# Projection of three gated blocks in fp32 by quarters of the array, in place of an fp16 split

**Profile.** How to read it: one execution, slowest core, us unless ns; L and a number is a source line. 1 busy time by engine, 2 the same in 40 slices (tenths; PEclk the granted TensorE clock), 3 DMA queues, 4 the chain that set the end, 5 groups by cost and what they waited for, 6 DMA issues and landing times.

```text
span 323.4 us, 5716 instructions
## 1 busy us (share of the span) xinstructions
PE 260.7 (81%) x1862; PEld 207.5 (64%) x1862; DVE 265.9 (82%) x594; ACT 184.3 (57%) x330; POOL 206.1 (64%) x253
## 2 busy tenths in 40 slices
PE   2889788899967987778899377979769977889980
PEld 1768554599955774445899277954258844459870
DVE  1589988969999899999999985368986988887993
ACT  2508888668433387866664253135453868859430
POOL 1322689998394407995995960089944078997096
PEclk9979999999997999999999859999996999999995
DMA  7400000000000000000000000000000000000024
GB/s 245 189 0 3 1 2 0 3 0 2 0 1 2 0 0 2 0 3 0 2 1 2 0 0 0 2 2 0 0 2 0 0 3 0 2 0 2 1 99 162
DMA packets 2761, 5.93 MB, mean 18 GB/s; under 512 B 304, under 2 KB 432, under 8 KB 2736
## 3 DMA queue, kind: packets, MB, share of 16 engines
q1 hardware_dynamic: 2448, 4.93, 4.2%
q10 hardware_dynamic: 288, 0.68, 0.7%
HBM read 3.51 MB, written 2.10 MB: 17 GB/s over the span
## 4 chain that ended last, share of the span: by engine, by line
DVE 37%; PE 24%; POOL 17%; ACT 9%; issue 8%; DMA 2%; POOLq 1%; ACTq 1%; DVEq 0%; SPq 0%
DVE ab L738 4%; DVE strip_raw L720 4%; DVE part_sums L784 4%; ACT gates L513 4%; PE ps L951 4%; POOL ab L412 3%; PE ps L939 3%; PE ps L1006 3%; PE ps L1129 2%; DVE sums L699 2%; DVE stats L654 2%; PE ps L1046 2%; POOL strip_raw L452 2%; POOL centred L267 2%; DMA x<-x_grid 2%
## 5 line engine op out<-in xcount | busy, mean ns | idle before, releaser
L1006 PE MATMUL ps<-w_high,square 128*128 128x320 f16 x192 | 53.9, 300 | 12.9 <-DVE ab L738 11.2
L513 ACT ACTIVATE gates<-ps,undo 128x384 f32<-128x384 f32 x96 | 52.8, 582 | 17.8 <-PE ps L1007 17.1
L738 DVE TENSOR_TENSOR ab<-ps,gates 128x256 f32<-128x256 f32 x96 | 52.5, 601 | 8.9 <-ACT gates L513 8.3
L1007 PE MATMUL ps<-w_low,square 128*128 128x320 f16 x192 | 53.6, 299 | 0.0
L412 POOL TENSOR_TENSOR ab<-gates,rstd x22 | 28.1, 1308 | 18.5 <-DVEq L820 18.5
L1006 PEld LDWEIGHTS ps<-w_high,square 128*128 128x128 f16 x192 | 18.6, 97 | 31.1 <-DVE ab L738 19.4
L939 PE MATMUL ps<-params,x 128*128 128x128 f32 x96 | 20.1, 375 | 16.0 <-POOL x L417 5.0
L399 POOL TENSOR_TENSOR gate_const<-gates,c_out 128x512 f32<-128x512 f32 x22 | 30.4, 1380 | 2.7
L400 POOL TENSOR_TENSOR x<-x,gate_const 128x512 f32<-128x512 f32 x22 | 29.1, 1323 | 1.7
L951 PE MATMUL ps<-params 128*128 128x256 f32 x104 | 30.0, 435 | 0.0
L939 PEld LDWEIGHTS ps<-params,x 128*128 128x128 f32 x96 | 15.8, 194 | 19.5 <-DVE x L843 6.6
(11 more groups left out here) (162 smaller groups left out, 659.2 us busy)
## 6 DMA issues: line engine op xcount, KB each, us to landing
x<-x_grid SPq DMA_DIRECT2D x8, 256.0 KB, 6.4
x_new_grid<-x SPq DMA_DIRECT2D x8, 256.0 KB, 2.2
params<-params_dram SPq DMA_DIRECT2D x1, 713.0 KB, 7.8
params<-params_dram ACTq DMA_DIRECT2D x1, 598.5 KB, 6.2
params<-params_dram ACTq DMA_DIRECT2D x1, 64.0 KB, 4.0
```

Of the source, the lines that this page charges most:

```text
L513: act.activation(dst, src[:, :, :, 0:GATES], ACT.Sigmoid, scale=undo[n][:, 0:1]).then_inc(s["gated"], 1)
L738: dve.tensor_tensor(dst, lin, gate, ALU.mult).then_inc(s["operands"], 1)
L1006: pe.matmul(out, rows, w_high[:, :], start=True, stop=False)
L1007: last = pe.matmul(out, rows, w_low[:, :], start=False, stop=True)
```

**Old kernel.**

| | before |
|---|---|
| time, median of 3 runs | 324.08 us (324.04 to 324.57) |
| profiled execution: time, span | 325.32 us, 323.4 us |
| TensorE matmul busy | 260.7 us (81%), 1862 instructions |
| VectorE busy | 265.9 us (82%), 594 |
| ScalarE busy | 184.3 us (57%), 330 |
| GpSimd busy | 206.1 us (64%), 253 |
| chain that ended last | VectorE 37%, TensorE 24%, GpSimd 17%, ScalarE 9% |

**Reference program.**

```python
x = x + L0(_gn(x)); x = x + L1(_gn(x)); x = x + L2_conv(_gn(x)); x = x + L3(_gn(x))

def L3(x, ...):                                       # L0 has biases, L1 a mask on p
    xn = layer_norm(x)                                # over the 32 channels
    g_in = sigmoid(xn @ w_g_in.T)                     # 64 columns
    p = (xn @ w_p_in.T) * g_in                        # 64 columns
    a, b = p[..., :32], p[..., 32:]
    t = einsum('bikd,bjkd->bijd', a, b)               # 128 x 128 x 128 for each channel
    g_out = sigmoid(xn @ w_g_out.T)                   # 32 columns
    return g_out * (layer_norm(t) @ w_p_out.T)
```

**Change tried.** The projection is done in fp32. z is no longer split: four rows of 32 channels (128 columns) are transposed at once, so that each row's channels lie in 32 of the 128 partitions, and each row is multiplied by its own matmul of 32 partitions by the 160 folded weight columns, of which a copy lies in each quarter of the partitions. Centring writes the rows of a group in a changed order, so that a set takes its four rows from two strips and two quarters, in two banks. Copies out of PSUM add 1.0 to the transposed values, which brings in the biases that are folded into the weights (before, the fp16 scaling constant did). Gates are stored by sets of four rows with the row innermost, and the operands are written with the four rows of a set side by side. The scale operands that undid the fp16 scaling, the fp16 weights and the search for the largest weight are gone. The first chunk of positions has two groups in place of three, and group 0 is scaled out of PSUM.

```diff
-CHUNKS = ((0, 3), (3, 5), (5, 8))
+CHUNKS = ((0, 2), (2, 5), (5, 8))
 POOL_SCALED = {0: (3, 4, 5, 6, 7), 1: (5, 6, 7), 3: (3, 4, 5, 6, 7)}
-STACK_VECTOR = {0: (1, 3, 4, 6, 7), 1: (1, 3, 5, 7), 3: (1, 3, 4, 6, 7)}
+Z_VECTOR = (0, 1, 2, 4, 6)
...
+        def gate_set(t):
+
+            return gates[:, t * SET_ROWS * GATES:(t + 1) * SET_ROWS * GATES]
 
         def gate_out(g):
-            return by_row(gates[:, g * RPG * GATES:(g + 1) * RPG * GATES], GATES)[:, :, 2 * CH:GATES]
+
+            sets = gates[:, g * RPG * GATES:(g + 1) * RPG * GATES].rearrange("p (t n r) -> p t r n", r=SET_ROWS, n=GATES)
+            return sets[:, :, :, 2 * CH:GATES]
+
+        def by_set(t):
+
+            return t.rearrange("p (t r c) -> p t r c", r=SET_ROWS, c=CH)
...
-                def high(g):
-                    wait_scaled(act, n, g)
-                    act.activation(piece(g, 0), by_row(group(centred, g)), ACT.Copy, bias=Z_SCALE).then_inc(s["high"], 1)
-
-
                 def gate(t):
                     act.wait_ge(s["projected"], t + 1)
-                    if t == 0:
-                        act.wait_ge(weights_split, TRIANGLES.index(n) + 1)
-                    src = ps[:, set_bank(t):set_bank(t) + 2, 0:FOLDED].rearrange("p b (r n) -> p b r n", r=2)
-                    dst = gates[:, t * SET_ROWS * GATES:(t + 1) * SET_ROWS * GATES]
-                    dst = dst.rearrange("p (b r n) -> p b r n", b=2, r=2)
-                    act.activation(dst, src[:, :, :, 0:GATES], ACT.Sigmoid, scale=undo[n][:, 0:1]).then_inc(s["gated"], 1)
-
-
-                def keep_stack(g):
-                    if g not in STACK_VECTOR[n]:
-                        act.wait_ge(s["stacked"], g + 1)
-                        act.activation(stacks[:, g * 2 * BANK:(g + 1) * 2 * BANK], stack_bank(g), ACT.Copy)\
-                           .then_inc(s["stack_kept"], 1)
-
-                centre_and_square(0, 6)
-                high(0)
-                high(1)
-                centre_and_square(6, GROUPS)
+                    src = ps[:, set_bank(t):set_bank(t) + 2, 0:2 * PROJ].rearrange("p b (k n) -> p n k b", n=PROJ)
+                    dst = gate_set(t).rearrange("p (n k b) -> p n k b", k=2, b=2)
+                    act.activation(dst, src[:, 0:GATES, :, :], ACT.Sigmoid).then_inc(s["gated"], 1)
+
+
+                def keep_z(g):
+                    if g not in Z_VECTOR:
+                        act.wait_ge(s["z_turned"], g + 1)
+                        act.activation(group(z_strips, g), z_bank(g), ACT.Copy, bias=1.0).then_inc(s["z_kept"], 1)
+
+                act.wait_ge(s["centred"], 1)
+                act.activation(group(square, 0), ps[:, 0, :], ACT.Square).then_inc(s["squared"], 1)
+                centre_and_square(1, GROUPS)
                 if n == 0:
                     act.wait_ge(params_loaded[2], 16)
                     unfold(1)
-                keep_stack(0)
+                keep_z(0)
                 for g in range(GROUPS):
-                    if g + 2 < GROUPS:
-                        high(g + 2)
                     gate(SPS * g)
                     if g + 1 < GROUPS:
-                        keep_stack(g + 1)
+                        keep_z(g + 1)
                     for t in range(SPS * g + 1, SPS * (g + 1)):
                         gate(t)
...
                 with pool.Fori(GATE_VECTOR[n], GROUPS) as g:
                     gate = gates[:, bass.ds(g * RPG * GATES, RPG * GATES)]
-                    gate = gate.rearrange("p (r n) -> p r n", n=GATES)[:, :, 2 * CH:GATES]
-                    r = rstd[:, bass.ds(g * RPG, RPG)].unsqueeze(2).to_broadcast([128, RPG, CH])
-                    out = group(gate_rstd, g).rearrange("p (r c) -> p r c", c=CH)
-                    pool.tensor_tensor(out, gate, r, ALU.mult).then_inc(s["gate_scaled"], 1)
+                    gate = gate.rearrange("p (t n r) -> p t r n", r=SET_ROWS, n=GATES)[:, :, :, 2 * CH:GATES]
+                    r = rstd[:, bass.ds(g * RPG, RPG)].rearrange("p (t r) -> p t r", r=SET_ROWS)
+                    r = r.unsqueeze(3).to_broadcast([128, SPS, SET_ROWS, CH])
+                    pool.tensor_tensor(by_set(group(gate_rstd, g)), gate, r, ALU.mult).then_inc(s["gate_scaled"], 1)
...
-                        last = act.activation(kept, src, f, scale=undo[n][:, 1:2])
+                        last = act.activation(kept, src, f)
...
-            row_max, bound, factor = (w_range[:, i:i + 1] for i in range(3))
-
-            def weight_range(n):
-                dve.wait_ge(weights_kept, TRIANGLES.index(n) + 1)
-                dve.tensor_reduce(row_max, w_folded[:, :], AX.X, ALU.max)
-                link(dve.tensor_reduce(bound, w_folded[:, :], AX.X, ALU.min))
-                dve.scalar_tensor_tensor(row_max, bound, -1.0, row_max, ALU.mult, ALU.max).then_inc(range_ready, 1)
-
-            def split_weights(n):
-                i = TRIANGLES.index(n)
-                dve.wait_ge(range_summed, i + 1)
-                dve.tensor_scalar(bound, ps[:, range_bank[n], RANGE_AT:RANGE_AT + 1], TINY, None, ALU.max)\
-                   .then_inc(range_kept, 1)
-                dve.wait_ge(range_kept, i + 1)
-                link(dve.reciprocal(factor, bound))
-                link(dve.tensor_scalar(factor, factor, W_SCALE, None, ALU.mult))
-                dve.tensor_scalar(undo[n][:, 0:1], bound, 1.0 / (W_SCALE * Z_SCALE), None, ALU.mult)
-                link(dve.tensor_scalar(w_high[:, :], w_folded[:, :], factor, None, ALU.mult))
-                dve.tensor_tensor(undo[n][:, 1:2], undo[n][:, 0:1], undo[n][:, 0:1], ALU.mult)
-                dve.scalar_tensor_tensor(w_low[:, :], w_folded[:, :], factor, w_high[:, :], ALU.mult, ALU.subtract)\
-                   .then_inc(weights_split, 1)
...
                     at = slice(CHUNKS[k][0] * RPG, CHUNKS[k][1] * RPG)
-                    link(dve.tensor_scalar(var[:, at], sums[:, at], Z_SCALE ** -2 / CH, Z_SCALE ** -2 * EPS, ALU.mult, ALU.add))
...
-                    scale_group(dve, g).then_inc(s["scaled"], 1)
-
-                def low(g):
-                    dve.wait_ge(s["high"], g + 1)
-                    dve.scalar_tensor_tensor(piece(g, 1), by_row(group(centred, g)), Z_SCALE, piece(g, 0),
-                                             ALU.add, ALU.subtract).then_inc(s["low"], 1)
-
-
-                def keep_stack(g):
-                    if g in STACK_VECTOR[n]:
-                        dve.wait_ge(s["stacked"], g + 1)
-                        dve.tensor_copy(stacks[:, g * 2 * BANK:(g + 1) * 2 * BANK], stack_bank(g))\
-                           .then_inc(s["stack_kept_vector"], 1)
+                    if g == 0:
+                        r = rstd[:, 0:RPG].unsqueeze(2).to_broadcast([128, RPG, CH])
+                        dve.tensor_tensor(by_row(group(centred, 0)), by_row(ps[:, 0, :]), r, ALU.mult).then_inc(s["scaled"], 1)
+                    else:
+                        scale_group(dve, g).then_inc(s["scaled"], 1)
+
+                def keep_z(g):
+                    if g in Z_VECTOR:
+                        dve.wait_ge(s["z_turned"], g + 1)
+                        dve.tensor_scalar(group(z_strips, g), z_bank(g), 1.0, None, ALU.add).then_inc(s["z_kept_vector"], 1)
 
 
                 def operands(t):
                     dve.wait_ge(s["gated"], t + 1)
-                    lin = ps[:, set_bank(t):set_bank(t) + 2, 0:FOLDED].rearrange("p b (r n) -> p b r n", r=2)[:, :, :, GATES:PROJ]
-                    rows = gates[:, t * SET_ROWS * GATES:(t + 1) * SET_ROWS * GATES]
-                    gate = rows.rearrange("p (b r n) -> p b r n", b=2, r=2)[:, :, :, 0:2 * CH]
-                    dst = ab[:, :].rearrange("p (c r) -> p r c", r=SIDE)[:, t * SET_ROWS:(t + 1) * SET_ROWS, :]
-                    dst = dst.rearrange("p (b r) c -> p b r c", b=2)
-                    dve.tensor_tensor(dst, lin, gate, ALU.mult).then_inc(s["operands"], 1)
+                    lin = ps[:, set_bank(t):set_bank(t) + 2, 0:2 * PROJ].rearrange("p b (k n) -> p n k b", n=PROJ)
+                    gate = gate_set(t).rearrange("p (n k b) -> p n k b", k=2, b=2)[:, 0:2 * CH, :, :]
+                    dst = ab[:, :].rearrange("p (c r) -> p c r", r=SIDE)[:, :, t * SET_ROWS:(t + 1) * SET_ROWS]
+                    dst = dst.rearrange("p c (k b) -> p c k b", b=2)
+                    dve.tensor_tensor(dst, lin[:, GATES:PROJ, :, :], gate, ALU.mult).then_inc(s["operands"], 1)
 
                 position_sums(0)
                 position_norm(0)
                 scale(0)
                 scale(1)
-                low(0)
                 position_sums(1)
                 position_norm(1)
-                low(1)
+                keep_z(0)
+                keep_z(1)
                 scale(2)
                 position_sums(2)
                 position_norm(2)
                 for g in range(GROUPS):
-                    if g + 1 < GROUPS:
-                        keep_stack(g + 1)
                     operands(SPS * g)
+                    operands(SPS * g + 1)
```

(148 more changed lines are left out.)

25 lines of the change are left out of this document (1 added, 24 removed).

**Outcome.** Change in run time: +10.8%.

| | before | after |
|---|---|---|
| median of 4 executions | 324.32 us (324.04 to 326.1) | 359.92 us (359.33 to 360.4) |
| span and mean granted clock, profiled execution | 323.4 us, 0.952 | 357.5 us, 0.781 |

The ratio is 1.108 (95% interval 1.104 to 1.113): slower by 35.6 us, where 16 us less had been forecast.

A forecast was written before the change was run, and what follows sets the result against it. No engine alone was taken to set the projection's pace: TensorE 0.56, ScalarE 0.58, VectorE 0.60 us a set. Terms 5 + 2 + 4 + 3 + 2 + 4 - 3 - 1 = 16 us off 324 gave 308 us, range 296 to 338.

The forecast's parts named there:

- The step that failed: Projection stages: a set's four fp32 matmuls take 0.58 us if two quarters work at once, about the pace before.
- The overlap of quarters: Projection: quarter matmuls run concurrently; if not, 0.57 us more for each of 96 sets, about 350 us; slower had 0.23.
- The projection at full clock: Projection stages: without the fp16 split, 5 us off layer 1 and 1 us off each other stage.
- The starts: The three starts, high and low halves before the first turn: without the fp16 split, 4 us off.
- GpSimd's output scaling: Output stages: GpSimd reads gates one element in four, so its scaling slows; 3 us added.
- The product copies: Copies of the product out of PSUM lose their scale operand: 48 copies by 0.09 us, 4 us off.
- The weight split in layer 0: Layer 0's output stage: weight splitting goes, 1.42 us for w_low on the chain and its small neighbours; 3 us off.
- the one beside the convolution: Before the convolution: the same weight splitting goes, 2 us off.
- The fp32 transposes: Projection: four fp32 transposes a group at 0.23 us cost 0.92 us; 1 us added to the total for them.

**Why the prediction was wrong.**

**The main cause.** The forecast was 308 us and the kernel took 359.92 us, 35.6 more than before. TensorE's granted clock was 0.50 (1.2 GHz) in all three projections, where it had been 1.00 in the kernel before. In the changed kernel each set of four rows is projected by four fp32 matmuls on 32 of the array's 128 rows (quarters). The projections took 107.2 us instead of 82.9, and the product stretches that begin at that clock 5.3 us more. With nothing changed but ten unread full-height matmuls in TensorE's idle time ahead of the fourth set, the two executions whose clock held (0.95 in the mean, as before) took 323.5 us, 36.4 us less, and the two that lost part of it 343 and 345 us. So the clock accounts for the loss; and with the clock held the change gains nothing, since the kernel before took 324.07 us beside it.

**The step that failed.** The prediction took the rate of the new matmuls, 0.58 us for a set, from rows at full clock, and had no term for the clock. It fails in two ways. First, TensorE has an idle stretch of 5.6 us after three sets, since VectorE waits 3.14 us for GpSimd's reciprocal deviations and then sums three groups; the clock goes from 1.00 to 0.50 in it. With that stretch filled, both traced executions came through it at 1.00 in all three layers. Second, matmuls on 32 rows don't win it back: TensorE was busy 34.27 of 34.30 us behind the gap and stayed at 0.50. With the same matmuls on all 128 rows the clock was lost in a gap of 3.49 us and back at 1.00 a few us later, and one full-height matmul ahead of each set kept it at 1.00 through all three projections. Quarters that start at 1.00 don't secure it either: with the idle stretch filled it fell in the midst of a projection in some layers and held in others. The Trainium skill, "TensorE: Matmul & The Clock Gate", Part 1, says that the default state of the array's clock is throttled and that activity releases it. By that rule a TensorE that is busy without a pause would come back to full clock, and the 34.27 us at 0.50 differ; the measurement decides. Why quarters hold the clock at one time and not at another stays open.

**The overlap of quarters: right, and named as the risk in vain.** The prediction gave 0.58 us a set if two quarters work at once, and named as its only way to be slower that they don't overlap, about 350 us. They do: at full clock twenty-four records took 1.36 us on 32 rows and 3.53 us on 128, and at full clock a set occupied 56.3/96 = 0.59 us with TensorE's idle stretch filled. The Trainium skill, "TensorE: Matmul & The Clock Gate", Part 3, says that matmuls in distinct row tiles of the array run at once, and the traces agree, with 2.6 to one. That 0.59 meets 0.58 so closely is in part luck: in a dense run a set took 1.36/3 = 0.45 us, and a set alone 0.81. The total near 350 us came about by another road.

**The projection at full clock.** The prediction took 7 us off it in all. In the execution with the clock held it is 9.0 us shorter than before, 73.9 instead of 82.9: 1.8, 4.4 and 2.8 us by layer, where 1, 5 and 1 had been forecast. This term was sized well. What is left looks like a ring of waits, which wasn't tested: a lone set of matmuls takes 0.81 us, the sigmoid 0.49, the operands 0.42, with three pairs of banks, so no engine is busy throughout.

**The starts: wrong sign.** The prediction took 4 us off them, for the two halves of the split. First centring to first operands took 51.1 us for three layers instead of 45.8, because the first chunk of positions went from three groups to two and VectorE came to wait for GpSimd. With that one line put back it took 43.5 us, and the kernel 352.0 us, 7.9 us less than the changed one. So all that the change does otherwise ahead of the first operands was worth 2.3 us, and the chunk cost 7.6; the prediction had no term for that line of the diff.

**GpSimd's output scaling: too small.** The prediction allowed 3 us. One multiply went from 1308 to 1586 ns with the gates read one element in four, and the three output stages from 31.5 to 36.4 us, 4.9 us.

**The product copies: a gain that didn't reach the span.** The prediction took 4 us off for the copies of the product out of PSUM, which lose their scale operand, at 0.09 us each. They lost 0.053 and 0.058 (738 to 685 ns, 732 to 674), but at full clock layer 3 took 17.65 us from its last operands to its first output multiply, where it had taken 17.78: 0.13 us, where the 4 us would be 1.3 a layer. TensorE's product matmuls end last there. In layer 1 the way from the last operands to the first output multiply took 2.5 us longer (26.4 instead of 23.9); its cause stays open.

**The small terms.** The weight split in layer 0 was to give 3 us: end of product to first output multiply went from 13.45 to 10.75 us there, 2.7 us. For the one beside the convolution 2 us were expected, and the stretch from layer 1's last addition to layer 3's centring went from 59.9 to 57.3 us. The third place, at the start of the program, had no term: start to first centring went from 22.95 to 20.25 us in the traced executions. The fp32 transposes were priced at 0.92 us a group; they leave one record each, and cost 1.05 us at the low clock, and 0.66 us for four, with their last one's tail, at the full one.

**What is left of the gain.** With the first chunk put back and TensorE's idle time filled, the three executions that held the clock took 313.5 to 314.1 us, 3.1% less than the kernel before. The other three didn't hold it and took 332 to 335 us. Once the clock is at 1.00 and the first chunk is back at three groups, the change is worth about 10 us of the 16 forecast, and quarter matmuls don't secure that clock. Whether broader matmuls can be mixed in without breaking the overlap wasn't tried: the one arrangement run, one ahead of each set, cost more than it saved (366.26 us with TensorE's idle time filled too).

**What to carry to other kernels.**

Price a TensorE stage at the clock it will have, not the one it had: when matmuls are narrowed to part of the rows, or an idle stretch of some microseconds comes ahead of them, work out the stage at 1.2 GHz too, and give that case a chance. Read every line of a diff that moves a boundary between engines, such as the size of a first chunk; here one such line cost 7.6 us and opened the longest part of TensorE's gap. A kernel whose executions fall in two groups should be judged by the granted clock of each, not by its median.

**What the runs showed of the hardware that was not expected.**

- Matmuls on 32 rows kept TensorE busy 34.27 of 34.30 us at a granted clock of 0.50; with the same count and columns on 128 rows it was back at 1.00 within about 4 us of work, after a fall in a gap of 3.49 us.
- A stream of quarter matmuls that started at 1.00 held it through a 25 us projection in some layers and fell to 0.50 in the midst of one in others of the same execution (at 47.0 and 139.1 us in one, 59.3 us in another), with no wait over 0.43 us around the fall.
- A full-height fp32 matmul of 128 columns ahead of each set of quarters occupied 0.47 us and the set 0.81, against 0.59 for the set without it; the kernel grew by 0.44 us a set for the first such matmul and by 0.23 for a second.
- VectorE's multiply of 256 fp32 elements took 422 ns when its results lay in runs of four elements, and 601 ns when each lay 512 bytes from the next; the order of its reads changed too, so the two weren't told apart.
- GpSimd's multiply of 512 elements took 1586 ns reading one gate in four elements, 1308 ns reading runs of 32.
